# Dealing the norm and router turns of an expert loop anew, the bias product first, GpSimd held back during the gate casts

### What does this kernel compute?

```python
# end of block 1: RMS norm of the recurrence's output, added to h
rms = jnp.sqrt(jnp.mean(out * out, axis=-1, keepdims=True) + 1e-08)
h = h + out / rms * norm_scale
# block 2: 8 experts, all of them computed, weighted by a router
x = layernorm(h)
w = softmax(mean(x, axis=0) @ Wr + br)               # per position
a = relu(bn(x @ W1[e] + b1[e])); a = relu(bn(a @ W2[e] + b2[e]))
h = h + sum_e w[e] * (a @ Wo[e] + bo[e])
# block 3 (a selective scan) begins with layernorm(h)
```

### Which lines change?

The turns are dealt in another order. Both RMS sums of the last third leave the loop and stand ahead of it (banks 2 and 3); the two mean sums of the second third enter the loop at units 0 and 1; every later turn moves by a unit or so. TensorE runs the first layers of units 0 and 1, and the second layer of unit 0, before the rows turn. The square of the last third goes from GpSimd to VectorE. GpSimd waits for the first gate parts before it makes the scan's selection and convolution weights, and scales the last third ahead of two squares. The product with the expert biases, until now the last of the sum in PSUM, is the first. ScalarE's and VectorE's parts follow the same deal.

```diff
-                 ("rms", 1, 0, 0), ("rms", 1, 1, 1), ("logits", 0, 0, 5), ("rows", 0, 0, 5), ("mean2", 1, 0, 7), ("mean2", 1, 1, 0)]
-        UNIT_TURNS = {1: ("var2", 1, 0), 2: ("var2", 1, 1), 3: ("rms", 2, 0), 4: ("logits", 1, 0), 5: ("rms", 2, 1),
-                      6: ("rows", 1, 0), 7: ("mean2", 2, 0), 8: ("mean2", 2, 1), 9: ("mean3", 0, 0), 10: ("var2", 2, 0),
-                      11: ("var2", 2, 1), 12: ("mean3", 0, 1), 13: ("logits", 2, 0), 14: ("var3", 0, 0), 15: ("rows", 2, 0),
-                      16: ("var3", 0, 1), 18: ("mean3", 1, 0), 19: ("mean3", 1, 1), 21: ("var3", 1, 0), 22: ("var3", 1, 1)}
+                 ("rms", 1, 0, 0), ("rms", 1, 1, 1), ("rms", 2, 0, 2), ("rms", 2, 1, 3), ("logits", 0, 0, 7), ("rows", 0, 0, 7)]
+        UNIT_TURNS = {0: ("mean2", 1, 0), 1: ("mean2", 1, 1), 2: ("var2", 1, 0), 3: ("var2", 1, 1), 4: ("mean2", 2, 0),
+                      5: ("logits", 1, 0), 6: ("mean2", 2, 1), 7: ("rows", 1, 0), 8: ("var2", 2, 0), 9: ("var2", 2, 1),
+                      10: ("mean3", 0, 0), 11: ("logits", 2, 0), 12: ("mean3", 0, 1), 13: ("rows", 2, 0), 14: ("var3", 0, 0),
+                      15: ("var3", 0, 1), 18: ("mean3", 1, 0), 19: ("mean3", 1, 1), 20: ("var3", 1, 0), 21: ("var3", 1, 1)}
...
 # TensorE
-            for name, k in (("var2", 0), ("rms", 1)):
+            for name, k in (("var2", 0), ("rms", 1), ("rms", 2)):
...
-                last = both_pairs(0, ew("E3", e), twin(hwb, n % 2), e == 0, False)
-                if e == E - 1:
+                if e == 0:
                     pe.wait_ge(s("bias_weights"), k + 1)
                     for p in range(NPAIR):
-                        last = nc.tensor.matmul(PS[:, p, 0:G], w("ebias")[0:32], wT[0:32, cols(k)], start=False, stop=True,
-                                                skip_group_check=True)
+                        nc.tensor.matmul(PS[:, p, 0:G], w("ebias")[0:32], wT[0:32, cols(k)], start=True, stop=False,
+                                         skip_group_check=True)
+                last = both_pairs(0, ew("E3", e), twin(hwb, n % 2), False, e == E - 1)
...
+            wait_turn_read(pe, turn_at("rms", 2, 1))
             layer1(0)
-            take_turn("rows", 0)
-            take_turn("mean2", 1, 0)
-            take_turn("mean2", 1, 1)
+            layer1(1)
...
+            layer2(0)
+            take_turn("rows", 0)
             for n in range(NX):
-                if n + 1 < NX:
-                    layer1(n + 1)
-                layer2(n)
+                if n:
+                    if n + 1 < NX:
+                        layer1(n + 1)
+                    layer2(n)
                 spread_weight(n)
...
 # ScalarE: rms_log(2, 0), rms_log(2, 1) behind rms_root(1); rms_root(2) in unit 0; the others by the new deal
...
 # GpSimd
             scale_hr(1)
-            square_hr(2)
+            pool.wait_ge(s("gate_ready"), 1)
             pool.wait_ge(s("u_ps"), NT)
             nc.gpsimd.tensor_copy(pick...)
             nc.gpsimd.tensor_tensor(win_tap...)
             bias_weights(0)
+            scale_hr(2)
             square_centred(2, 1)
-            scale_hr(2)
+            square_centred(2, 2)
             bias_weights(1)
-            square_centred(2, 2)
             square_centred(3, 0)
...
 # VectorE
-            tt(hr[:, :, a], hr[:, :, a], WV[0][:, :, a], ALU.add).then_inc(s("gated_last"), 1)
+            step(tt(hr[:, :, a], hr[:, :, a], WV[0][:, :, a], ALU.add))
+            tt(third(WV[1], 2), third(hr, 2), third(hr, 2), ALU.mult).then_inc(s("hr_squared"), 1)
             scale(2, 0)
             gate_logits(0)
             gate_parts(0)
+            gate_rows(0)
             add_hr(1)
-            gate_rows(0)
-            centre(2, 1, 0)
-            centre(2, 1, 1)
...
 # VectorE in the loop (unit): centre(2,1,0) 0, centre(2,1,1) 1, add_hr(2) 3, scale(2,1) and centre(2,2,0) 4,
 # gate_logits(1) 5, gate_parts(1) and centre(2,2,1) 6, gate_rows(1) 7, scale(2,2) and centre(3,0,0) 10,
 # gate_logits(2) 11, gate_parts(2) and centre(3,0,1) 12, gate_rows(2) 13, scale(3,0) 16, centre(3,1,.) 18, 19, scale(3,1) 22
```

More of the change, by code:

```diff
@@ L666, in layer3 @@
                     pe.wait_ge(s("ffn_out"), k)
-                last = both_pairs(0, ew("E3", e), twin(hwb, n % 2), e == 0, False)
-                if e == E - 1:
+                if e == 0:
                     pe.wait_ge(s("bias_weights"), k + 1)
                     for p in range(NPAIR):
-                        last = nc.tensor.matmul(PS[:, p, 0:G], w("ebias")[0:32], wT[0:32, cols(k)], start=False, stop=True,
-                                                skip_group_check=True)
+                        nc.tensor.matmul(PS[:, p, 0:G], w("ebias")[0:32], wT[0:32, cols(k)], start=True, stop=False,
+                                         skip_group_check=True)
+                last = both_pairs(0, ew("E3", e), twin(hwb, n % 2), False, e == E - 1)
                 last.then_inc(s("l3_ps"), 1)
+            wait_turn_read(pe, turn_at("rms", 2, 1))
             layer1(0)
-            take_turn("rows", 0)
-            take_turn("mean2", 1, 0)
-            take_turn("mean2", 1, 1)
+            layer1(1)
             pe.wait_ge(s("experts_pick"), 1)
             pe.wait_ge(s("inter_moved"), NT)
-            wait_turn_read(pe, turn_at("rows", 0))
             wait_turn_read(pe, turn_at("var2", 0, 1))
+            layer2(0)
+            take_turn("rows", 0)
             for n in range(NX):
-                if n + 1 < NX:
-                    layer1(n + 1)
-                layer2(n)
+                if n:
+                    if n + 1 < NX:
+                        layer1(n + 1)
+                    layer2(n)
                 spread_weight(n)
@@ L689, in _ @@
                     take_turn(*UNIT_TURNS[n])
-                if n == 1:
-                    wait_turn_read(pe, turn_at("rms", 1, 1))
-                    wait_turn_read(pe, turn_at("mean2", 1, 1))
                 if n >= 1:
@@ L1172, in _ @@
             rms_root(1)
+            rms_log(2, 0)
+            rms_log(2, 1)
             act.wait_ge(s("gated"), 3)
@@ L1193, in unit_chain @@
             def unit_chain(n):
-                if n == 1:
+                if n == 0:
+                    rms_root(2)
+                elif n == 2:
                     var_log(2, 1, 0)
-                elif n == 2:
+                elif n == 3:
                     var_log(2, 1, 1)
                     var_root(2, 1)
-                elif n == 3:
-                    rms_log(2, 0)
-                elif n == 4:
+                elif n == 5:
                     gate_exp(1)
[L1204 to L1207, removed]
+                elif n == 8:
                     var_log(2, 2, 0)
-                elif n == 11:
+                elif n == 9:
                     var_log(2, 2, 1)
                     var_root(2, 2)
-                elif n == 13:
+                elif n == 11:
                     gate_exp(2)
@@ L1215, in unit_chain @@
                     var_log(3, 0, 0)
-                elif n == 16:
+                elif n == 15:
                     var_log(3, 0, 1)
                     var_root(3, 0)
+                elif n == 20:
+                    var_log(3, 1, 0)
                 elif n == 21:
-                    var_log(3, 1, 0)
-                elif n == 22:
                     var_log(3, 1, 1)
@@ L1457, in square_hr @@
             def square_hr(k):
[L1459 to L1462, removed]
+                pool.wait_ge(s("gated"), k + 1)
                 nc.gpsimd.tensor_tensor(third(WV[1], k), third(hr, k), third(hr, k), ALU.mult).then_inc(s("hr_squared"), 1)
@@ L1796, in _ @@
             gate_parts(0)
+            gate_rows(0)
             add_hr(1)
-            gate_rows(0)
-            centre(2, 1, 0)
-            centre(2, 1, 1)
             def unit_chain(n):
-                if n == 3:
+                if n == 0:
+                    centre(2, 1, 0)
+                elif n == 1:
+                    centre(2, 1, 1)
+                elif n == 3:
+                    add_hr(2)
+                elif n == 4:
                     scale(2, 1)
-                elif n == 4:
+                    centre(2, 2, 0)
+                elif n == 5:
                     gate_logits(1)
-                elif n == 5:
+                elif n == 6:
                     gate_parts(1)
-                elif n == 6:
+                    centre(2, 2, 1)
+                elif n == 7:
                     gate_rows(1)
[L1812 to L1817, removed]
+                elif n == 10:
+                    scale(2, 2)
                     centre(3, 0, 0)
+                elif n == 11:
+                    gate_logits(2)
                 elif n == 12:
-                    scale(2, 2)
+                    gate_parts(2)
                     centre(3, 0, 1)
                 elif n == 13:
[L1823 to L1826, removed]
                     gate_rows(2)
-                elif n == 17:
+                elif n == 16:
```

(2 more changed lines are left out.)

### Where does the old version spend its time?

The page is one execution under the profiler, slowest core; times in us unless marked ns, Lnnn a source line. Parts: engine busy times, 40 slices in busy tenths (PEclk is TensorE's granted clock), DMA queues, the critical chain, the costliest instruction groups (busy, mean ns, idle before and its releaser), DMA issues.

```text
span 965.2 us, 11633 instructions
## 1 busy us (share of the span) xinstructions
PE 773.8 (80%) x3741; PEld 294.0 (30%) x3741; DVE 766.1 (79%) x1115; ACT 494.7 (51%) x1071; POOL 556.5 (58%) x375
## 2 busy tenths in 40 slices
PE   7886455579799999678888987798888888888795
PEld 4443232257434344211211211121211111114463
DVE  1236899989644536799999999999999999995476
ACT  1347230226365656755555556565655555553652
POOL 0021298656511000178999999989999999881200
PEclk9998586659899999865666567756667667659898
DMA  9210000000000000110101101101011011000001
GB/s 388 87 65 1 1 0 0 0 1 3 1 1 1 2 1 1 43 30 22 48 15 34 45 7 44 31 18 48 21 28 48 13 36 46 3 0 1 0 1 48
DMA packets 19931, 28.47 MB, mean 29 GB/s; under 512 B 9759, under 2 KB 18975, under 8 KB 19103
## 3 DMA queue, kind: packets, MB, share of 16 engines
q1 hardware_dynamic: 19871, 27.73, 9.5%
HBM read 13.02 MB, written 1.13 MB: 15 GB/s over the span
## 4 chain that ended last, share of the span: by engine, by line
PE 42%; DVE 31%; issue 13%; ACT 8%; POOL 3%; SPq 1%; DMA 1%; DVEq 0%; POOLq 0%; ACTq 0%
DVE pair_arrays L1949 11%; PE PS L830 6%; DVE pair_arrays L1931 6%; PE PS L800 6%; PE PS L639 5%; PE PS L473 3%; DVE pair_arrays L1680 3%; PE PS L812 3%; ACT token_weights L990 3%; ACT pair_arrays L990 2%; DVE big L1694 2%; PE PS L932 2%; POOL pair_arrays L1511 2%; PE PS L576 1%; SPq L445 1%
## 5 line engine op out<-in xcount | busy, mean ns | idle before, releaser
L1949 DVE TENSOR_TENSOR_SCAN pair_arrays<-PS,pair_arrays 128x369 f32<-128x369 f32 (+1 forms) x384 | 332.2, 907 | 7.7 <-ACT PS L990 7.7
L1511 POOL TENSOR_TENSOR pair_arrays<-pair_arrays 128x736 f32<-128x736 f32 x192 | 309.3, 1621 | 35.4 <-DVE pair_arrays L1949 34.1
L990 ACT ACTIVATE PS<-PS,A_negative 128x368 f32<-128x368 f32 x384 | 191.6, 538 | 110.7 <-PE PS L812 110.3
L830 PE MATMUL PS<-pair_arrays,weights 128*32 128x368 f32 x768 | 134.1, 738 | 1.0 <-POOL pair_arrays L1511 1.0
L1931 DVE TENSOR_TENSOR pair_arrays<-pair_arrays,PS 128x736 f32<-128x736 f32 x144 | 129.1, 897 | 4.7 <-PE PS L800 4.5
L800 PE MATMUL PS<-spread_rows,token_weights 96*128 96x368 bf16 x192 | 66.3, 439 | 36.3 <-DVE pair_arrays L1931 22.6
L1519 POOL TENSOR_TENSOR pair_arrays<-pair_arrays,token_weights 128x736 f32<-128x736 f32 x48 | 84.0, 1750 | 18.9 <-DVE big L1905 18.9
L800 PE MATMUL PS<-pair_arrays,token_weights 96*128 96x368 bf16 x192 | 69.0, 456 | 25.8 <-DVE pair_arrays L1931 19.3
L1413 POOL TENSOR_TENSOR big<-pair_arrays 128x1104 f32<-128x1104 f32 (+12 forms) x21 | 49.1, 2351 | 68.9 <-DVE pair_arrays L1665 39.5
L533 PE MATMUL PS<-big,weights 128*128 128x368 f32 (+12 forms) x126 | 54.0, 591 | 33.6 <-DVE big L1694 32.5
L812 PE MATMUL PS<-pair_arrays,token_weights 96*128 96x368 bf16 x192 | 69.0, 454 | 8.6 <-DVE pair_arrays L1949 7.5
(11 more groups left out here) (208 smaller groups left out, 1148.0 us busy)
## 6 DMA issues: line engine op xcount, KB each, us to landing
big<-in_x SPq DMA_DIRECT2D x4, 2048.0 KB, 17.4
spread_rows<-pair_arrays SPq DMA_DIRECT2D x96, 46.0 KB, 1.9
pair_arrays<-pair_arrays SPq DMA_DIRECT2D x96, 46.0 KB, 1.9
spread_rows<-big SPq DMA_DIRECT2D x48, 46.0 KB, 1.9
pair_arrays<-big SPq DMA_DIRECT2D x48, 46.0 KB, 1.9
weights<-in_wts SPq DMA_DIRECT2D x1, 2171.5 KB, 17.8
big<-in_wexp SPq DMA_DIRECT2D x1, 1536.0 KB, 6.7
out_h<-big SPq DMA_DIRECT2D x8, 128.0 KB
```

The lines of the kernel that those rows point to most:

```text
L830: last = nc.tensor.matmul(PS[r:r + DB, seg % 2, 0:G], w("ysel")[:, (i // 2) * DB:(i // 2 + 1) * DB], hcbuf[t % NRING][:, h, :], start=Fals ...
L990: return nc.scalar.activation(o, i, fn, **kw)
L1511: nc.gpsimd.tensor_tensor(hcbuf[t % NRING], hbuf[t % NRING], c4(seg).unsqueeze(1).to_broadcast([128, 2, G]), ALU.mult).then_inc(s("hc_read ...
L1949: nc.vector.tensor_tensor_scan(hwide[t % NRING][:, h, c:GC], PS[:, 4 + 2 * (t % 2) + h, c:GC], bwide[t % NRING][:, h, c:GC], 0.0, ALU.mult ...
```

### How fast was the old version?

| what | value |
|---|---|
| time, median of 3 runs | 967.84 us (966.12 to 968.33) |
| profiled execution: time, span | 967.05 us, 965.2 us |
| PE busy | 773.8 us (80%) |
| DVE busy | 766.1 us (79%) |
| POOL busy | 556.5 us (58%) |
| ACT busy | 494.7 us (51%) |
| expert matmuls L639, share of the chain from 230 to 440 us | 20.7% |
| usual duration of 24 expert matmuls on the chain | 2.02 us |

### What was predicted before the run?

TensorE was taken to set the loop's pace, with VectorE's router chain ahead of it; gains of 4.9, 0.8, 1.6 and 1.3 less 1.0 and 1.2 made 6.4 us off, predicting 961.5 us, between 957.5 and 966.

### Did it help?

Faster: a run takes 0.64% less time than it did.

The changed kernel takes 960.93 us, the median of 4 runs (959.81 to 961.82), against 968.09 us for the kernel before (966.12 to 968.37, 4 runs). The ratio is 0.9936, with a 95% interval from 0.9921 to 0.9951. The profiled execution took 961.51 us, its span is 959.6 us.

A forecast was written before the change was run, and what follows sets the result against it.

The forecast's parts named there:

- its sum of 6.4 us: Router start and expert loop: 4.9 + 0.8 - 1.0 + 1.6 + 1.3 - 1.2 = 6.4 us off.
- The second router: Second router: 1.6 us back from the cast, about 1.3 more from matmuls behind it, with the spread and turn.
- The largest term of the sum: Start of the loop: unit 1's third layer begins some 4.9 us earlier, with one turn (0.8) less to do.
- holding GpSimd until the parts are ready gives back about 2.0: First router: the first cast of gate parts, 2.17 us beside GpSimd, takes 0.18 with GpSimd idle.
- TensorE running cold: Start of the loop: a TensorE that comes cold out of its wait takes back about 1 us.
- the bias product only moves: Expert loop: putting the bias product first in the sum shifts it, with no cost counted.
- about 0.5 more each: Second and third router: rows turns wait in bank 7 for a centring, each adding this to a 0.58 us wait.
- The strongest way in which the gain could have been lost: Released GpSimd casts delay gate-row copies, and TensorE's clock falls at both routers and the start: 970 us; slower 0.05.
- a place that the forecast took for unaffected: Behind the loop: no gain was counted there, only that nothing has slack to swallow the loop's gain.

### Why the time was forecast well, and where its sum was wrong

The main cause of the gain is that GpSimd no longer works while VectorE casts the gate parts, above all at the second router. With two waits of GpSimd put into the old kernel and nothing else changed, the loop's stretch fell from 99.89 to 95.70 us and the kernel took 960.46 us, as much as the whole change (960.93). With the wait at the second router alone the stretch fell by 2.91 us and the kernel took 961.83. The kernel before, executed 27 times beside them, took 966.68 (960.74 to 968.98). In the old trace a cast of 128 x 24 elements took 2.17 and 1.75 us beside GpSimd, and 0.18 with GpSimd idle. The Trainium skill, on its page "SBUF — State Buffer" in the section "Who interferes with whom", says that VectorE and GpSimd share one pair of SBUF ports, that VectorE's casts and its operations on two SBUF inputs can want it, and that the later one is blocked until the other has finished. The traces agree on the blocking: a two-input product of 0.18 us took 1.43 beside GpSimd. They go further in one point: the cast of 2.17 us was held up by two GpSimd instructions in a row, and not only by the first.

The forecast of 961.5 us met the time, but not by its sum of 6.4 us, and that it came so near is luck. The loop, to which the whole sum belonged, gave only 3.06 us; the stages behind it, for which nothing was counted, gave 3.81, and the part ahead of it took 1.27 back. Point by point:

- The second router was sized right: a shorter cast and matmuls that do not run cold, 1.6 and 1.3, together 2.9 us; a wait of GpSimd there, put into the old kernel alone, measured 2.91.
- The largest term of the sum fails: the third layer of the loop's second unit was counted to begin 4.9 us earlier. It began 1.89 us earlier, counted from the first variance turn ahead of the loop. The next point says why.
- The step "holding GpSimd until the parts are ready gives back about 2.0" at the first router fails. In the new order that wait is worth 0.05 us (the loop takes 96.88 without it, 96.83 with it), in the old order 1.28. The new order puts 16 matmuls ahead of the rows turn, and these run at a granted clock of 0.50, 2.73 us, and end about 2 us after the gate parts. The parts came 2.4 us earlier, the rows turn 0.65. The forecast took 2.0 for the cast and further time for the deal as if both could be had; for TensorE running cold it took about 1 off, and these 16 matmuls take 1.33 more than 16 at full clock (1.40).
- The step "the bias product only moves" fails. As the first of the sum it has to wait for VectorE's reading of the sum before, 1.20 us in unit 17, which has no turn to fill the wait, and the 24 matmuls behind it then take 3.60 us instead of 2.08, at a granted clock of 0.57. With the product put back to the end the loop is 1.44 us shorter and the kernel took 957.45 us, the fastest of all.
- The new deal of turns, with all else of the change but the bias product, is worth 0.31 us: 95.70 us for the old deal with both waits, 95.39 for the new one with the bias product last. It starts the loop earlier and then gives that back. Two rows turns wait 0.93 us each instead of 0.58, where about 0.5 more each was forecast; one variance turn, now a unit earlier, waits 0.96 us for GpSimd's square, which was not forecast.
- The strongest way in which the gain could have been lost, by GpSimd's released instructions holding up the copies of the gate rows and by a fallen clock at both routers and the start, came about only in part. Those instructions were done at 259.61 us, before the copies of the gate rows began at 260.00, and behind the second router's longer wait the clock stayed at 1.00; at the start it was 0.50, where the old kernel's two mean turns had run at 0.54.
- So the loop is -4.19 (both waits) - 0.31 (deal) + 1.44 (bias product first) = -3.06 us.
- The rest of the gain came from a place that the forecast took for unaffected. Directly behind the loop the old kernel's mean turn takes 2.79 us at a granted clock of 0.50, in three traces of three; in the five traces with an edit it takes 1.47 or 1.48, and that stage is 1.62 us shorter. The scan, without an edit, is 555.3 us in all three traces of the old kernel and 551.3 to 554.3 in the others, 2.2 shorter in the changed kernel, at a mean granted clock of 0.71 instead of 0.68. Against it, the part ahead of the loop, also unedited, takes 1.0 to 2.7 us longer in the three traces with the new order. Of that, 1.0 to 1.25 us lie in 48 matmuls some 12 us into the program, which took 17.44 us in all five traces of the old order and 18.47 to 18.69 in the three of the new.

What is shown: the share of each edit in the loop, by the runs. The loop's length repeats within 0.03 us in the three traces of the old kernel, so that even the 0.31 us lie outside it, though each variant has one trace only. What is not shown is that the gain behind the loop belongs to the edits: the three traces of the old kernel agree there, but among 27 executions of it four took under 963 us at a mean granted clock of 0.773 to 0.781, as the changed kernel does (0.770 to 0.776). It is no accident of one pair of traces either: the medians of the old kernel and of the old kernel with both waits lie 6.2 us apart, 2.0 more than the loop gave. What also stays open is why TensorE's clock falls behind the old loop and not behind the old loop with one wait more, where the same instructions stand ahead of it; and what makes those 48 matmuls slower in the new order; the granted clock there was 1.00 and thus no lower than the 0.90 before.

The times of the changed kernel, of the same without the first wait, and of the old order with one wait or both overlap (959.19 to 965.72 us); so the sizes above are read from the traces' stages and not from the times. Only the kernel with the bias product last, 956.29 to 958.25, stands apart from all the others by its time.

### What carries over to other kernels?

Look for short VectorE operations that take ten times their usual duration, and see whether GpSimd is at work beside them: letting GpSimd start a little later is a one-line edit, and here two such lines were worth a whole new deal. An operation that opens an accumulation inherits the wait for the reader of the sum before (here 1.20 us), so put what can go anywhere at the sum's end, unless something else fills that wait. And a gain at one wait can be had only once: before adding up terms, ask which engine is late once the first one is out of the way.

### What did the runs show of the hardware?

In the kernel before, VectorE's first cast of the gate parts waited out two GpSimd instructions that stood back to back:

```profile
255.32 1.03 POOL L1491 CAST token_weights<-weights 96x1024 bf16<-96x1024 f32 x1
...
256.31 1.25 POOL L1493 TENSOR_TENSOR token_weights<-weights 128x512 f32<-128x512 f32 x1
```

The cast began at 255.45 us, 0.13 after the first of them, and ended at 257.61, 0.05 after the second. In the changed kernel without GpSimd's first wait a product began at 256.39 and ended at 257.82, 0.04 after GpSimd's second instruction.

TensorE's clock went to its lower level behind a wait of only 1.20 us (granted clock 0.57 on average over the 24 matmuls that took 3.60 us), while waits of 0.93 and 0.96 us in the same loop left it at 1.00. The length of the wait alone does not decide: behind the loop a wait of 1.01 us was followed by 0.50 in the three traces of the old kernel and by 1.00 in the old kernel with one wait of GpSimd or both.

Slice by slice over the scan the granted clock was the same, to 0.01, in all three traces of the kernel before, and another in each of the others but two, which agreed with each other; the scan's length differed with the kernel by up to 4 us. What sets the pattern is not shown, and the mean clock of 0.749 to 0.781 over 27 executions of the kernel before shows that one kernel can have more than one.
